# A routed feed-forward kernel: routing logits and token rows from one product with the routing weights and the identity side by side

**Trace summary.** How to read it: one execution, slowest core, us unless ns; L and a number is a source line. 1 busy time by engine, 2 the same in 40 slices (tenths; PEclk the granted TensorE clock), 3 DMA queues, 4 the chain that set the end, 5 groups by cost and what they waited for, 6 DMA issues and landing times.

```text
span 135.6 us, 3054 instructions
## 1 busy us (share of the span) xinstructions
PE 113.7 (84%) x890; PEld 103.5 (76%) x891; DVE 59.0 (44%) x201; ACT 65.8 (49%) x139; POOL 55.8 (41%) x70
## 2 busy tenths in 40 slices
PE   6598984999999999977999789999999999991000
PEld 6498975999999899955688578997889988890000
DVE  0400347625392745463993333453433554330053
ACT  3574648865871770136555435554465554630000
POOL 6120730079647947804704314952234322346000
PEclk9999999999999999999999999999999999999655
DMA  4999999999201001130431111102111122001363
GB/s 97 296 318 302 307 355 385 382 295 313 65 0 63 21 0 60 44 83 20 120 100 43 38 44 39 44 26 46 39 33 37 31 62 63 20 27 44 108 246 118
DMA packets 18434, 16.04 MB, mean 118 GB/s; under 512 B 2272, under 2 KB 14565, under 8 KB 18418
## 3 DMA queue, kind: packets, MB, share of 16 engines
q1 hardware_dynamic: 16976, 13.57, 33.7%
q0 software_dynamic: 1152, 2.13, 4.8%
q10 hardware_dynamic: 290, 0.14, 0.4%
HBM read 12.57 MB, written 3.52 MB: 119 GB/s over the span
## 4 chain that ended last, share of the span: by engine, by line
PE 55%; DMA 13%; DVE 10%; SPq 10%; issue 5%; ACT 4%; POOL 1%; POOLq 0%; ACTq 0%
PE cond_out L944 11%; PE small L1077 5%; PE bank L1068 5%; PE cond_out L888 5%; PE cond_out L886 5%; PE cond_out L887 5%; PE bank L1077 5%; DMA pair_out<-y_sb,wi_raw 4%; DMA w_raw<-in_L_ffn_W 4%; DMA wi_raw<-pair_out 3%; PE bank L886 3%; PE bank L887 2%; PE bank L888 2%; DVE h_sb L813 2%; PE tokens_ps L1049 2%
## 5 line engine op out<-in xcount | busy, mean ns | idle before, releaser
L429 POOL DMA_INDIRECT pair_out<-y_sb,wi_raw x20 | 19.7, 983 | 35.5 <-DVE y_sb L821 32.3
L400 POOL DMA_INDIRECT slot_rows<-rows,slot_u x16 | 16.3, 1016 | 23.3 <-DVE slot_u L691 19.7
L944 PE MATMUL cond_out<-h_sb,wo_sb 128*128 128x128 f32 x192 | 24.6, 279 | 0.3 <-ACT h_sb L471 0.3
L944 PEld LDWEIGHTS cond_out<-h_sb,wo_sb 128*128 128x128 f32 x192 | 22.7, 192 | 0.7 <-issue 0.6
L544 ACT ACTIVATE h_sb<-cond_out,wi_raw 128x512 f32<-128x512 f32 x20 | 13.8, 688 | 18.6 <-PE cond_out L888 18.6
L886 PE MATMUL cond_out<-w_hi,slot_xlo 128*128 x40 | 17.5, 436 | 0.0
L808 DVE TENSOR_TENSOR slot_xlo<-tokens_ps,slot_xhi 128x128 fp32r<-128x128 f32 x20 | 5.8, 290 | 26.2 <-ACT slot_xhi L540 26.2
L886 PE MATMUL bank<-xT_hi,wi_lo 128*128 128x256 f32 x44 | 13.5, 308 | 3.8 <-ACT h_sb L471 2.2
L471 ACT ACTIVATE h_sb<-bank 128x512 f32<-128x512 f32 x22 | 13.0, 595 | 6.2 <-PE bank L888 5.5
L888 PE MATMUL cond_out<-w_hi,slot_xhi 128*128 x40 | 15.8, 395 | 0.0
L813 DVE SCALAR_TENSOR_TENSOR h_sb<-cond_out,wi_raw,h_sb 128x512 f32<-128x512 f32 x20 | 14.9, 744 | 1.9 <-ACT h_sb L544 1.8
(11 more groups left out here) (126 smaller groups left out, 183.2 us busy)
## 6 DMA issues: line engine op xcount, KB each, us to landing
w_raw<-in_L_ffn_W SPq DMA_DIRECT2D x16, 256.0 KB, 5.3
w_sb<-in_L_ffn_W SPq DMA_DIRECT2D x8, 256.0 KB, 6.7
wi_raw<-slot_rows SPq DMA_DIRECT2D x20, 66.0 KB, 1.9
wi_raw<-in_L_cond_wi SPq DMA_DIRECT2D x4, 256.0 KB, 4.8
wo_sb<-in_L_cond_wo SPq DMA_DIRECT2D x4, 256.0 KB, 5.5
wi_raw<-pair_out SPq DMA_DIRECT2D x4, 256.0 KB, 4.1
wi_raw<-in_L_cond_swi SPq DMA_DIRECT2D x2, 256.0 KB, 4.1
wo_sb<-in_L_cond_swo SPq DMA_DIRECT2D x2, 256.0 KB, 4.6
```

Source lines behind the costliest of these rows:

```text
L400: pool.indirect_dma_start(slot_rows[:, :], bass.IndirectOffsetOnAxis(slot_u[:, r:r + 1], 0), rows[:, r, :], None).then_inc(s_rows_out[u == ...
L429: pool.indirect_dma_start(pair_out[:, :], bass.IndirectOffsetOnAxis(slot_x[:, j % STEPS, D:D + 1].bitcast(U32), 0), y_sb[:, j % OUTS, :], ...
L944: ins = mm(o, wo_sb[:, wi_of(u, q), k, :], h_sb[:, q, k * S + h * P:k * S + (h + 1) * P], start=(k == 0), stop=(k == KC - 1))
```

**Timings so far.**

- time, median of 3 runs: 140.47 us (137.69 to 142.51)
- time of the profiled execution: 137.47 us
- its span: 135.6 us
- mean granted TensorE clock in it: 0.967 of full speed
- TensorE matmul busy: 113.7 us (84%)
- TensorE weight load busy: 103.5 us (76%)
- ScalarE busy: 65.8 us (49%)
- VectorE busy: 59.0 us (44%)
- GpSimd busy: 55.8 us (41%)
- chain that ended last: PE 55%, DMA 13%, DVE 10%, SP queue 10%, issue 5%, ACT 4%

**Task.**

```python
# conditional part: two shared experts and one chosen by the batch's label, weighted by a gate
s0 = _dense(x, swi[0], swo[0])            # _dense: relu(x @ wi) @ wo
s1 = _dense(x, swi[1], swo[1])
h = relu(einsum('bsd,bdf->bsf', x, wi[type_label]))
eo = einsum('bsf,bfd->bsd', h, wo[type_label])
gate_in = concatenate([eo[:, 0], s0[:, 0], s1[:, 0]], axis=-1)
w = softmax(relu(gate_in @ g1) @ g2, axis=-1)[:, :, None, None]
X = eo * w[:, 0] + s0 * w[:, 1] + s1 * w[:, 2]
...
# routed part: two of eight experts for each token
logits = einsum('btd,de->bte', X, Wg) + bg
topv, topi = top_k(logits, 2)
w = softmax(topv, axis=-1)
xs = X[:, :, None, :] * w[..., None]
out = X
for e in range(8):
    h = silu(einsum('btsd,dh->btsh', xs, W1[e])) * einsum('btsd,dh->btsh', xs, W3[e])
    y = einsum('btsh,hd->btsd', h, W2[e])
    out = out + where(topi == e, y, 0.0).sum(axis=2)
return x + out
```

**Change tried.** Wg (8 columns) and the identity (128 columns) now lie side by side in one SBUF tensor, wg_ident. For each block of 128 tokens one product of the block with the 136 columns gives the logits in the first 8 output columns and the token rows in the other 128. Both outputs now lie in the PSUM tensor tokens_ps, where before the logits were in the tensor small; the gate's one-column output moves behind them. The semaphore of the transposes is gone: ScalarE copies the rows after VectorE has read the logits (s_lgt), and VectorE overwrites yT after the product (s_log).

```diff
-        gate_hid_ps = tokens_ps[:, TPB * D:TPB * D + 1]
+        gate_hid_ps = tokens_ps[:, TPB * (E + D):TPB * (E + D) + 1]
-        route_log_ps = small[:, 16:16 + TPB * E].rearrange("p (t e) -> p t e", e=E)
-        ytok_ps = tokens_ps[:, 0:TPB * D].rearrange("p (t d) -> p t d", d=D)
+        routed_ps = tokens_ps[:, 0:TPB * (E + D)].rearrange("p (t c) -> p t c", c=E + D)
+        route_log_ps, ytok_ps = routed_ps[:, :, 0:E], routed_ps[:, :, E:]
...
-        wg_sb = sb("wg_sb", [P, E])
+        wg_ident = sb("wg_ident", [P, E + P])
+        wg_sb, ident = wg_ident[:, 0:E], wg_ident[:, E:]
-        ident = sb("ident", [P, P])
...
             def rows_of(u):
-                act.wait_ge(s_tok, u + 1)
+                act.wait_ge(s_lgt, u + 1)
...
             def combine(u):
                 if u >= 1:
-                    dve.wait_ge(s_tok, u)
+                    dve.wait_ge(s_log, u)
...
-            def route_logits(u):
+            def route(u):
                 for t in range(TPB):
-                    ins = mm(route_log_ps[:, t, :], yT[:, t * P:(t + 1) * P], wg_sb[:, :], start=True, stop=True)
+                    ins = mm(routed_ps[:, t, :], yT[:, t * P:(t + 1) * P], wg_ident[:, :], start=True, stop=True)
                 ins.then_inc(s_log, 1)
-                for t in range(TPB):
-                    ins = tr(ytok_ps[:, t, :], yT[:, t * P:(t + 1) * P], ident[:, :])
-                ins.then_inc(s_tok, 1)
```

More of the change, by code:

```diff
@@ L202, in adaln_ffn_kernel @@
                                        sem("cond_down_done"))
-        s_g1, s_g2, s_log, s_tok, s_cnt, s_tot = (sem("gate_hidden_done"), sem("gate_logits_done"), sem("route_logits_done"),
-                                                  sem("tokens_transposed"), sem("ranks_done"), sem("totals_done"))
+        s_g1, s_g2, s_log, s_cnt, s_tot = (sem("gate_hidden_done"), sem("gate_logits_done"), sem("routing_product_done"),
+                                           sem("ranks_done"), sem("totals_done"))
         s_tx, s_tu1, s_tu, s_th, s_td = (sem("slot_x_transposed"), sem("slot_up1_done"), sem("slot_up_done"),
@@ L1023, in _ @@
                     up(u, 1, 0)
-                    route_logits(u - 1)
+                    route(u - 1)
                 else:
-                    route_logits(u - 1)
+                    route(u - 1)
                     up(u, 1, 0)
@@ L1126, in _ @@
             warm(20)
-            route_logits(NU - 1)
+            route(NU - 1)
             warm(16)
```

**Forecast.** It took TensorE's stream to bound the first three units and a serial ScalarE-VectorE chain the last; 0.24 us gained and nothing lost gave 0.1 to 0.3 us less of 140, predicted as 140.1 us, range 137.6 to 142.3.

**Effect.** The kernel now needs 1.1% more time.

In the first measurement the changed kernel took 140.31 us (median of 4 executions, 139.72 to 140.43), and the kernel before, with one more execution than in the table above, 139.91 us (137.69 to 142.51). The ratio is 1.0107, with an interval of 1.0063 to 1.0151. It leaves out executions over 1.5% above the fastest of their kernel, here 140.47 and 142.51 us of the kernel before and none of the changed one, so it is not the quotient of the two medians, which is 1.003. It rests on two executions of the kernel before: over all four of each kernel the means are 140.19 and 140.00 us, 0.2 us apart with 95% bounds of -3.0 and +3.4 us. The profiled execution of the changed kernel took 140.29 us, its span is 138.5 us, and its mean granted clock 0.934 of full speed, where the kernel before had 135.6 us and 0.967.

A forecast was written before the change was run, and what follows sets the result against it.

The forecast's parts named there:

- a gain of 0.1 to 0.3 us: Whole kernel: TensorE's gain in three units, with the last unit unchanged, was to take 0.1 to 0.3 us off 140.
- The routed part and the loads of weights don't change: Everything outside the routing block: claimed to stay as it was, so it added nothing to the forecast.
- The terms of the sum: Routing: about 0.08 us gained in each of three units, 0.24 us together if all on the chain; last unit the same.
- four passes of 136 columns at 0.53 us: TensorE's routing product: about 0.13 us per pass, four in 0.53 us, where 0.61 us passed before the change.
- The gain was counted in three units: First three units, routing inside TensorE's stream: about 0.08 us saved in each, 0.24 us if all lies on the chain.
- the rival of the prediction (copies tied to VectorE's read): ScalarE's copies delay a relu per unit and the last chain, up to 0.5 us four times, 142.5 us; no separate chance.
- In the last unit the forecast had no cost: Last unit's serial chain: logits about 0.08 us later, ScalarE starting at 0.93 us against 0.92, the delay absorbed.
- The 0.24 us in which VectorE waited for the exponential: Last unit: VectorE's later steps wait 0.24 us for ScalarE's exponential, claimed to absorb the later logits.

**Why the prediction was wrong.**

The prediction gave 140.1 us with a range of 137.6 to 142.3, and the measured 140.31 us lies in it; that the two are so near is luck, as executions of the kernel before lie up to 6 us apart. It gave a gain of 0.1 to 0.3 us, and the first measurement had the changed kernel 1.1% slower, by more than its interval. The step that failed is the one that put everything outside the routing at nothing ("The routed part and the loads of weights don't change") and so took the kernel's time for a fixed path of waits, on which only the few tenths of the change would move. The spread of the runs was named only as the width of the range. It has a structure of its own: how long TensorE waits for a load in unit 1, and whether its clock falls there, is worth 2.65 us and differs from one execution of the same kernel to the next. The comparison of four executions each caught that, and not the change.

- **The main cause of the measured outcome is which executions met TensorE's lower clock, and not the change.** In unit 1 ScalarE splits W1 and W3 of expert 2 ahead of the relus that TensorE waits for, and that split waits for its load from DRAM. In the profiles where TensorE idled for 2.7 us or more there, its granted clock fell to 1.2 GHz for up to 7 us. The profiled execution of before waited 2.19 us and kept 2.4 GHz; that of the changed kernel waited 3.25 us and lost it, which made the work from there to unit 1's routing 2.35 us longer. A second fall in the last stage added 1.03 us, and 0.8 us came back later, where the kernel before waited for the load of a slot tile; the spans differ by 2.9 us. The unchanged kernel, run again, showed the same two falls: a wait of 2.71 us, the same slices at the lower clock, a span of 138.9 us, and 2.65 us more between the end of the wait and unit 1's routing than in its first profile. In both, the clock fell before the first routing product had begun.
- **The wait is long when TensorE comes early as much as when the load comes late.** The end of the wait moved little between these profiles: 22.04 us in the first one of the kernel before, 22.38 us in that of the changed kernel, 21.66 us in the second one of the kernel before. TensorE ran out of work at 19.85, 19.13 and 18.95 us. The second profile of the kernel before had the load 0.37 us sooner than its first and lost the clock all the same.
- **The 1.1% rests on two executions.** The ratio leaves out the two longest executions of the kernel before and compares with the other two (137.69 and 139.34 us). The means of all four are 140.19 us (changed) and 140.00 us (before), with bounds of -3.0 and +3.4 us on the difference. All four of the changed kernel had a mean granted clock of 0.946 or less; for those of the kernel before only the profiled one is on record, with 0.967.
- **The slowdown did not come back.** Run twice more, 12 executions each, the changed kernel had ratios of 0.9999 (0.9915 to 1.0083) and 1.0051 (0.991 to 1.019), and its means were 1.2 and 0.5 us under those of the kernel before. Over all 28 executions of the changed kernel (mean 138.87 us) and 67 of the kernel before (139.55 us) it is 0.7 us faster, with bounds of 0.1 and 1.3 us. A cost of 1 to 1.5 us of its own, the rival, is ruled out by these means. The ratios alone don't do it: the interval of the second still holds 1.011.
- **The times go with the clock.** Over the 91 executions with a clock on record (63 before, 28 changed) a straight line has each 0.01 of mean granted clock at 0.85 us. At the same clock the changed kernel is 0.1 us faster, with bounds of -0.5 and +0.3 us on the difference. Most of the 0.7 us is thus a higher mean clock (0.952 and 0.946).
- **Without the long idle time there is no such fall in the profiles.** With small products in TensorE's idle stretches, which leave the wait for the load where it is, the means were 136.61 us (before) and 136.46 us (changed), 3.0 and 2.0 us under those kernels without the products. With the split of expert 2 moved behind the relus, and small products in the idle stretches of the last stage, the kernel before took 135.67 us and the changed one 135.87 us (medians of 6); in neither profile did the clock fall before the end of the work. The means differ by 0.16 us in the changed kernel's favour in the first pair and by 0.13 us in the second. The differences are too small for those numbers of executions: their bounds are -1.0 and +0.7, and -1.7 and +1.4 us. Each of the four kernels still has executions 2 us or more above its shortest. Two of them have a trace: in the changed kernel with small products (139.38 us) 2.49 us of idle time were left behind the products and the clock fell; in the changed kernel with the split moved (136.63 us) TensorE waited for a store and a slot tile's load in the last stage, at 2.4 GHz.
- **The terms of the sum were near, and not exact.** The forecast had four passes of 136 columns at 0.53 us, and they took 0.46 us: the 0.98 us shown for eight passes of 128 columns include the last load's own 0.19 us, so one pass is (0.98 - 0.19) / 7 = 0.113 us and not 0.125. The saving is 0.15 us in place of 0.08. The Trainium skill's page "TensorE: Matmul & The Clock Gate", section "LDWEIGHTS (loading the stationary operand)", puts a weight load at about its number of columns divided by 1.2, in ns, which gives an estimate of 107 ns for 128. The trace's 0.113 to 0.115 us for a pass with 128 or 136 moving columns is near that. With 8 moving columns a pass took 0.09 us with the same 128 weight columns, which is less than the page's figure; so a pass isn't set by the load alone, and what sets it isn't shown.
- **The gain was counted in three units, and only one shows it.** From the start of unit 1's routing product to that of unit 2's passed 11.43 us before and 11.27 us changed. From unit 2's to the last unit's it took 12.47 us before and 12.53 us changed: in unit 3 the row copies stand ahead of the second shared expert's relus on ScalarE, they now begin after VectorE's read of the logits, the relus begin 1.90 us behind the product's start in place of 1.84, and TensorE waits for them. That is the rival of the prediction (copies tied to VectorE's read), and it costs 0.06 us over and above the lost saving, not 0.5 us. For the first routing product there is no such pair, as no profile of the unedited changed kernel kept 2.4 GHz there. In the pair with the split moved, where the clock is the same, the stretch from it to unit 1's routing took 12.45 us before and 12.56 us changed: TensorE waited for VectorE's choice of experts behind it, and the saving was lost.
- **In the last unit the forecast had no cost, and it is 0.06 us.** The logits come 0.12 us later and not 0.08 us (0.73 in place of 0.61 us for the product), and from the product's start to the first slot tile's product pass 4.84 us in place of 4.78. The 0.24 us in which VectorE waited for the exponential shrank to 0.18 us, so half of the delay was absorbed, where the forecast had all of it.
- The sum by the traces is 0.16 us gained with unit 1's routing and 0.06 us lost in each of two places. With 0.15 us for the first routing product it is about 0.2 us less, in the range that was forecast; with the 0.11 us lost in the pair above it is about nothing. Whether the change has a part in the clock, beyond chance, is open: 45 of 63 executions of the kernel before and 13 of 28 of the changed one had a mean granted clock under 0.955 (47 and 17 with those exactly at it). Filling the 0.28 us of idle time that the change opens behind the last product moved nothing, and no other link from the change to the clock was found.

**What to carry to other kernels.**

Before a change of some tenths of a microsecond is judged, look at how far executions of the same kernel lie apart and what differs between two of their traces: here a wait for a load that was sometimes 2 and sometimes 3 us long, and the clock behind it, were worth ten times the change. A wait is as long as the time between running out of work and the load, so both ends are to be compared. Where TensorE waits for an engine that waits for a load not needed yet, move that work behind what TensorE waits for; here this was worth 3.7 us (with some small products in other gaps), where the change itself was worth at most about 0.2 by the traces. The pace of short passes is to be read from start to start of loads, not from a group's busy time divided by its count.

**What the runs showed of the hardware.**

- TensorE's clock fell in the first stage, during the wait or within 1 us behind it, in the profiles with unit 1 waits of 2.49 (behind small products), 2.71, 3.03, 3.10, 3.25 and 3.43 us, and not in those with 2.19, 0.97 (behind small products) and almost none. The same kernel at the same place kept it once (2.19 us) and lost it once (2.71 us), and the time at the lower level differed (a mean granted clock of 0.65 and of 0.89 at 24 to 30 us with waits of 3.25 and 3.10 us). The Trainium skill's page "TensorE: Matmul & The Clock Gate", section "What's actually happening", says that the monitor of activity runs freely, and does not start with the kernel, so that the same kernel changes level at different points. The profiles agree with that in the waits of 3.25 and 3.10 us; they don't tell it apart from the length of the wait in the case of 2.19 and 2.71 us.
- A fall cost 2.65 us in the first stage, where TensorE is the bottleneck, and 1.0 us in the last stage, in the changed kernel and in the one before alike.
- Four passes of two float32 products take 0.36 us from first load to next load with 8 moving columns and 0.46 us with 136, so the 128 added columns cost 0.10 us where two transposes had cost 0.25 us.
